# Autocorrelation attention and an adapted linear layer: transposes of the weights ahead of the query spectrum, residual add ahead of the masks, largest-weight pass last

## The chip, the cores and the metric

The kernel runs on one core of a Trainium2 chip. The metric is the device time of one execution in microseconds (us). The kernel before took 3491.23 us, the median of three runs (3490.72 to 3499.8).

## What is computed

For 8 batches of 512 positions and 2048 channels, a normalised copy of `x` is correlated along the positions with a context, channel by channel. The 12 largest lags of each channel are weighted by a softmax, and the context is summed at these lags, with positions past the end clamped to the last one. The sum is added to `x`. A linear layer with low-rank adapters follows.

```
q = layernorm(x);  k = v = ctx                    # per batch and head, along the positions
corr = ifft(fft(q) * conj(fft(k))).real           # one correlation per channel
w, idx = top_k(corr, 12);  w = softmax(w)
out = sum_i w_i * v[min(idx_i + pos, L - 1)]
x = x + out
h = layernorm(x)
y = x + h @ kernel + bias + adapters(h)
```

## The kernel before

Stage 1 does the correlation and the weighted sum as products with tables of a discrete Fourier transform. The work is cut into 32 **steps**, a step being one batch b and one group g of 512 channels; step n = 4b + g, 0 to 31. Stage 2 does the linear layer, 32 tiles of 128 rows; the change does not touch it. Between the two, all engines and all stores of stage 1 finish.

There is no scheduler. Each engine has its own written list of instructions, and engines meet only at counted semaphores, so the order of the work is the order of the calls in each engine's function `step(b, g, ...)`. The names:

- **TensorE (PE)**, L831. In the step (b, g): `q_spectrum` (L765, matmuls at L752) makes the query spectrum of the *next* step in PSUM banks 0 to 3; `transpose_w` (L783, L790) turns the sparse weights `wd` of this step into banks 4 to 7; `z_spectrum` (L774, L745) makes a context spectrum of the next step in banks 4 to 7; `weight_spectra` (L794, L752); `correlation` (L806, L815) of the next step; `v_spectrum` (L756, L745) of the step after; `output` (L819, L827) of this step in banks 4 to 7.
- **VectorE (DVE)**, L997. `corr_products_even` (L866, L867) and `corr_products_odd` (L872, L873) multiply the query spectrum, `w_rest` (L923) makes the low half of the transposed weights, `row_statistics` (L907, L909), `out_products` (L941 to L957), `top_lags` (L964 to L987) finds the lags of the next step and ends in a reciprocal (L983) and four **masks** (L987) that write `wd`, one per 128 channels. Then comes a pass over the weights of the linear layer: `largest_weight` (L884) in steps 0 to 15, the second half of `weights_rest` (L877) in steps 16 to 31. Last is the **residual add**, `add_output` (L994), four instructions, one for each bank of the output.
- **ScalarE (ACT)**: `divide_w` (L671) scales the exponentials before each mask, `normalise` (L610), then `transposed_out` (L679) copies the transposes to `wt`, and more.
- **GpSimd (POOL)**: sums and differences (L498 to L551). The **DMA queue** is SyncE's (SP): its step waits in turn for `wx_used` (L884) or `wcl_ok` (L877), then for `out_add` (L994), stores the result to `x_scratch` (L463), and loads the next residual `xv` (L429).

The waits around the change. A transpose waits for the mask of its 128 channels and, in each step but the first, for all four residual adds of the step before, since these free banks 4 to 7:

```
pe.wait_ge(out_add, 4 * n)
pe.wait_ge(w_ready, 4 * n + j + 1)
```

A part i of the query spectrum waits for mask i, since the masks free banks 0 to 3 (`w_ready`, L771). `z_spectrum` waits for `w_rest` (`wt_lo`, L779), which waits for ScalarE's copy of the transposes. The residual add waits for its bank:

```
dve.wait_ge(out_spec, 4 * n + i + 1)
```

Of the kernel before, what the change touches and what calls it, by code (L numbers as in the profile page):

```python
# [81 lines left out]
def ahead(b, g, k):  # L82

    c = (g + k) // GPB
    return (b + c if c else b), (g + k) % GPB
# [7 lines left out]
def later(b, i):  # L93

    return not (isinstance(b, int) and b == 0 and i == 0)


def build(nc, x, ctx, gateT, w, bias, lora_a, lora_bT, lora_as, lora_bsT, fwd_tab, inv_tab, eye, rank_sel, nyq_mask, fwd_pair, out):
# [11 lines left out]
    with ExitStack() as outer:  # L110
# [221 lines left out]
        with ExitStack() as st:  # L332
# [87 lines left out]
            with nc.Block() as block:  # L420
# [320 lines left out]
                def _(pe):  # L741
# [23 lines left out]
                    def q_spectrum(b, g):  # L765
                        m, k = GPB * b + g, g % 2
                        pe.wait_ge(q_lo, 2 * m + 2)
                        pe.wait_ge(v_out, 4 * m + 4)
                        for i in range(4):
                            if later(b, g):  # L770
                                pe.wait_ge(w_ready, 4 * m - 3 + i)  # L771
                            forward_pair(i, i, (qh, ql[k]), i // 2).then_inc(q_spec, 1)

                    def z_spectrum(b, g):  # L774
                        m, k = GPB * b + g, g % 2
                        pe.wait_ge(z_fold, 2 * m + 2)
                        for i in range(4):
                            if later(b, g):
                                pe.wait_ge(wt_lo, 4 * m - 3 + i)  # L779
                            src = (zs[:, 0, :], zs[:, 1, :]) if i < 2 else (cg[:, k, 2, :], cg[:, k, 3, :])  # L780
                            forward(4 + TURN[i], i, src).then_inc(z_spec, 1)

                    def transpose_w(b, g):  # L783
                        n = GPB * b + g
                        if later(b, g):
                            pe.wait_ge(out_add, 4 * n)
                        for j in range(CT):
                            pe.wait_ge(w_ready, 4 * n + j + 1)
                            for k in range(4):
                                done = nc.tensor.transpose(ps[:, 4 + TURN[k], j * P:(j + 1) * P], wd[:, j, k * P:(k + 1) * P], ident[:, :])  # L790
                                if j == CT - 1:
                                    done.then_inc(wt_spec, 1)

                    def weight_spectra(b, g, lead):  # L794
                        n = GPB * b + g
                        if lead:
                            pe.wait_ge(cprod, 4 * n + 8)
                        pe.wait_ge(wt_lo, 4 * n + 4)
                        for i in range(4):
                            forward_pair(i, (ER, EI)[i % 2], (wt[:, 0], wt[:, 1]), i // 2).then_inc(w_spec, 1)  # L800
                        if lead:
                            pe.wait_ge(z_out, 4 * n + 8)
                        for i in range(4):
                            forward_pair(4 + i, (OR, OI)[i % 2], (wt[:, 0], wt[:, 1]), i // 2).then_inc(w_spec, 1)
# [24 lines left out]
                            last.then_inc(out_spec, 1)  # L829

                    def step(b, g, more, lead):  # L831
                        if lead:
                            q_spectrum(*ahead(b, g, 1))
                        transpose_w(b, g)
                        if lead:
                            z_spectrum(*ahead(b, g, 1))
                        weight_spectra(b, g, lead)
                        if lead:
                            correlation(*ahead(b, g, 1))
                        if more:  # L840
                            v_spectrum(*ahead(b, g, 2))
                        output(b, g)
# [7 lines left out]
                    for g in range(GPB):  # L850
                        step(0, g, True, True)
# [7 lines left out]
                def _(dve):  # L859
# [57 lines left out]
                    def w_rest(b, g):  # L917
                        n = GPB * b + g
                        if later(b, g):
                            dve.wait_ge(w_spec, 8 * n)  # L920
                        for k in range(4):
                            dve.wait_ge(wt_hi, 4 * n + k + 1)
                            nc.vector.scalar_tensor_tensor(out=wt[:, 1, k, :], in0=ps[:, 4 + TURN[k], :], scalar=WSCALE, in1=wt[:, 0, k, :],  # L923
                                                           op0=ALU.mult, op1=ALU.subtract).then_inc(wt_lo, 1)
# [31 lines left out]
                        dve.wait_ge(oprod, 9 * n + 9)  # L956
                        nc.vector.tensor_tensor(op[:, 1, OI, :], mhi[:, 0, :], mhi[:, 1, :], ALU.subtract).then_inc(hi_sum, 1)  # L957

                    def top_lags(b, g):

                        m = GPB * b + g
                        dve.sem_clear(own)
                        dve.wait_ge(corr_out, 4 * m + 4)
                        nc.vector.tensor_tensor(cr[:, :, 0:HALF], eo[:, :, 0:HALF], eo[:, :, HALF:L], ALU.add).then_inc(own, 1)  # L964
                        nc.vector.tensor_tensor(cr[:, :, HALF:L], eo[:, :, 0:HALF], eo[:, :, HALF:L], ALU.subtract).then_inc(own, 1)
                        dve.wait_ge(own, 2)
                        for j in range(CT):
                            nc.vector.max(m16[:, j, 0:8], cr[:, j, :]).then_inc(own, 1)
                        for j in range(CT):
                            dve.wait_ge(own, 6 if j == 0 else j + 3)  # L970
                            nc.vector.match_replace(eo[:, j, :], m16[:, j, 0:8], cr[:, j, :], NEG).then_inc(max_ok if j == 0 else own, 1)
                        for i, j in enumerate((1, 2, 3, 0)):
                            dve.wait_ge(own, min(7 + i, 9))
                            nc.vector.max(m16[:, j, 8:16], eo[:, j, :]).then_inc(own, 1)
                        dve.wait_ge(own, 13)
                        nc.vector.memset(m16[:, :, TOPK:16], NEG).then_inc(own, 1)
                        dve.wait_ge(own, 14)
                        for j in range(CT):
                            nc.vector.match_replace(eo[:, j, :], m16[:, j, 8:16], eo[:, j, :], NEG).then_inc(top12_ok if j == 0 else own, 1)
                        dve.wait_ge(z_ok, 4 * m + 4)  # L980
                        if later(b, g):
                            dve.wait_ge(wt_spec, 4 * m)
                        nc.vector.reciprocal(rz[:, :], zsum[:, :]).then_inc(rz_ok, 1)  # L983
                        for j in range(CT):
                            dve.wait_ge(own, max(15, 14 + j))
                            dve.wait_ge(w_scaled, 4 * m + j + 1)
                            nc.vector.scalar_tensor_tensor(out=wd[:, j, :], in0=eo[:, j, :], scalar=NEG, in1=ps[:, j, :],  # L987
                                                           op0=ALU.is_le, op1=ALU.mult).then_inc(w_ready, 1)

                    def add_output(b, g):  # L990
                        n = GPB * b + g
                        for i, t in enumerate(TURN):
                            dve.wait_ge(out_spec, 4 * n + i + 1)
                            nc.vector.scalar_tensor_tensor(out=xv[:, t, :], in0=ps[:, 4 + t, :], scalar=1.0 / (WSCALE * TSCALE),  # L994
                                                           in1=xv[:, t, :], op0=ALU.mult, op1=ALU.add).then_inc(out_add, 1)

                    def step(b, g, lead, rows, convert):  # L997
                        if lead:
                            corr_products_even(*ahead(b, g, 1))
                        w_rest(b, g)  # L1000
                        if lead:
                            corr_products_odd(*ahead(b, g, 1))
                        if rows:
                            row_statistics(b, g)
                        if convert:
                            weights_rest(b, g, 0)
                        out_products(b, g, lead)
                        if lead:
                            top_lags(*ahead(b, g, 1))
                        if convert:  # L1010
                            weights_rest(b, g, 1)
                        else:
                            largest_weight(b, g)
                        add_output(b, g)

                    corr_products_even(0, 0)
                    corr_products_odd(0, 0)
                    top_lags(0, 0)
                    for g in range(GPB):
                        step(0, g, True, True, False)  # L1020
                    with dve.Fori(1, B // 2) as b:
# [400 lines left out]
```

## Time and profile before

| | us |
|---|---|
| median of three runs | 3491.23 |
| the profiled execution, its own time | 3489.25 |
| span of the profiled execution | 3487.5 |
| TensorE busy | 3292.4 (94%) |
| VectorE busy | 1981.5 (57%) |
| GpSimd busy | 1562.0 (45%) |
| ScalarE busy | 929.6 (27%) |
| last residual add of stage 1 ends | 1917.3 |

Stage 1 takes the first 1917 us and stage 2 the rest. Times in the rows are microseconds from the start of the span. A row of a timeline gives the start, the duration (of the whole run of instructions where it ends in xN), the engine, the line, the operation and its tiles; in brackets stands the time that the engine was idle just before, and what ended it. Matmuls overlap in the rows: 32 of them with a mean of 600 ns can lie in 13.9 us.

### The profile page before, as it was taken

To read this page: it belongs to the slowest core of one execution; us is meant where nothing else is said; L and a number is where in the kernel's file an instruction comes from. 1 tells how busy PE (TensorE), PEld (TensorE's weight loads), DVE (VectorE), ACT (ScalarE), POOL (GpSimd) and SP (SyncE) were. 2 spreads that over 40 slices of the span, in tenths; PEclk is the share of its full clock that TensorE was granted. 3 is DMA by queue.
4 is the path that set the end of the run, shared out by engine and by line. 5 is a ranking of instruction groups with operands and counts; after the bars stand their busy time and mean duration, and the time that the engine had idled before them with its cause. 6 is when DMAs were issued, how large, how long until landed. Compare 5 with 4: busy or idle time off the path is not lost. (4 is left out here: it accounts for less than half of the span.)

```text
span 3487.5 us, 38120 instructions
## 1 busy us (share of the span) xinstructions
PE 3292.4 (94%) x14592; PEld 1640.8 (47%) x14592; DVE 1981.5 (57%) x2768; ACT 929.6 (27%) x1559; POOL 1562.0 (45%) x727
## 2 busy tenths in 40 slices
PE   7699999999998999999996799999999999999999
PEld 4354544545444554544543344444444444444444
DVE  4388889888897998988886223232323222232322
ACT  1434344343443444444441101110111011110100
POOL 0587878878777888878864111110111101111010
PEclk9799999999999999999998899999999999999999
DMA  7133242332424243342321901111111111111110
GB/s 310 65 112 134 93 151 94 133 120 106 150 84 160 105 169 129 121 150 94 132 94 60 292 37 37 58 49 58 39 44 49 58 49 38 45 49 58 49 49 25
DMA packets 125328, 335.59 MB, mean 96 GB/s; under 512 B 7648, under 2 KB 24160, under 8 KB 108800
## 3 DMA queue, kind: packets, MB, share of 16 engines
q1 hardware_dynamic: 125184, 333.64, 26.8%
q8 instruction: 94, 1.54, 0.2%
q14 instruction: 50, 0.41, 0.0%
HBM read 245.27 MB, written 88.34 MB: 96 GB/s over the span
## 5 line engine op out<-in xcount | busy, mean ns | idle before, releaser
L1250 PE MATMUL ps<-w_hi,h_hi 128*128 128x512 f16 x2048 | 780.0, 381 | 17.9 <-issue 16.2
L1251 PE MATMUL ps<-w_lo,h_hi 128*128 128x512 f16 x2048 | 779.8, 381 | 0.0
L1252 PE MATMUL ps<-w_hi,h_lo 128*128 128x512 f16 x2048 | 779.6, 381 | 0.0
L1145 POOL TENSOR_TENSOR rp<-ve,half 128x1 f32<-128x1 f32 x32 | 17.6, 551 | 1241.9 <-DVE ve L1303 1241.9
L1357 DVE SCALAR_TENSOR_TENSOR xt<-ps,w_back,xt 128x512 f32<-128x512 f32 x128 | 96.0, 750 | 747.4 <-PE ps L1252 746.4
L827 PE MATMUL ps<-op,it 128*128 128x512 f32 x1024 | 450.3, 598 | 19.6 <-DVE op L957 19.6
L752 PE MATMUL ps<-wt,fp 128*128 128x512 f16 x1536 | 339.9, 381 | 7.1 <-ACT spo L639 4.2
L1250 PEld LDWEIGHTS ps<-w_hi,h_hi 128*128 128x128 f16 x2048 | 201.1, 98 | 258.3 <-issue 27.8
L827 PEld LDWEIGHTS ps<-op,it 128*128 128x128 f32 x1024 | 196.4, 192 | 267.9 <-issue 262.4
L1252 PEld LDWEIGHTS ps<-w_hi,h_lo 128*128 128x128 f16 x2048 | 201.1, 98 | 243.8 <-issue 3.6
L1251 PEld LDWEIGHTS ps<-w_lo,h_hi 128*128 128x128 f16 x2048 | 201.1, 98 | 229.0 <-issue 3.8
L752 PEld LDWEIGHTS ps<-wt,fp 128*128 128x128 f16 x1536 | 150.9, 98 | 201.2 <-issue 21.6
L1181 ACT ACTIVATE axT<-ps 128x128 f16<-128x128 f32 x32 | 8.9, 278 | 884.8 <-PE ps L1255 884.8
L815 PE MATMUL ps<-it,cp 128*128 128x256 f32 x1024 | 233.5, 387 | 10.0 <-DVE vlast L947 6.2
L745 PE MATMUL ps<-cg,ft 128*128 128x512 f32 x512 | 230.2, 592 | 0.0
L541 POOL TENSOR_TENSOR mr<-mr 128x1024 f32<-128x1024 f32 x64 | 151.3, 2364 | 165.6 <-DVE mr L941 165.6
L815 PEld LDWEIGHTS ps<-it,cp 128*128 128x128 f32 x1024 | 194.9, 193 | 51.7 <-DVE vlast L947 16.5
L545 POOL TENSOR_TENSOR op<-mr 128x512 f32<-128x512 f32 x64 | 205.9, 3217 | 0.0
L1149 POOL TENSOR_TENSOR xt<-xt,brow 128x2048 f32<-128x2048 f32 x32 | 144.7, 4521 | 103.9 <-ACT h L1165 84.3
L647 ACT ACTIVATE eo<-ps 128x512 f32<-128x512 f32 x128 | 76.4, 597 | 376.5 <-PE ps L815 376.5
L752 PE MATMUL ps<-qh,fp 128*128 128x512 f16 x512 | 156.0, 387 | 12.3 <-DVE wd L987 8.5
L745 PE MATMUL ps<-zs,ft 128*128 128x512 f32 x256 | 117.4, 601 | 41.1 <-DVE wt L923 41.1
(149 smaller groups left out, 5177.6 us busy)
## 6 DMA issues: line engine op xcount, KB each, us to landing
cg<-ctx SPq DMA_DIRECT2D x32, 1024.0 KB, 5.1
xg<-x SPq DMA_DIRECT2D x32, 1024.0 KB, 7.4
xv<-x SPq DMA_DIRECT2D x32, 1024.0 KB
x_scratch<-xv SPq DMA_DIRECT2D x32, 1024.0 KB, 6.2
xt<-x_scratch SPq DMA_DIRECT2D x32, 1024.0 KB, 5.0
out<-xt SPq DMA_DIRECT2D x32, 1024.0 KB, 5.3
xrow<-x SPq DMA_DIRECT2D x24, 1024.0 KB, 5.0
xrow<-w SPq DMA_DIRECT2D x16, 1024.0 KB, 9.1
```

The source lines that it names most:

```text
L541: nc.gpsimd.tensor_tensor(mr[:, 0:2, :], mr[:, 0:2, :], mr[:, 2:4, :], ALU.add).then_inc(pair_sum, 1)
L545: nc.gpsimd.tensor_tensor(op[:, 0, r, :], mr[:, 0, :], mr[:, 1, :], ALU.add).then_inc(op_sum, 1)
L647: nc.scalar.activation(eo[:, j, :], ps[:, TURN[j], :], ACT.Copy).then_inc(corr_out, 1)
L745: last = nc.tensor.matmul(ps[:, bank, :], ft[:, k, kind, :], src[k], start=(k == 0), stop=(k == 1))
L752: last = nc.tensor.matmul(ps[:, bank, :], fp[:, tab, k, kind, :], pair[val][:, 2 * part + k, :], start=(k == 0 and i == 0), stop=(k == 1 a ...
L815: last = nc.tensor.matmul(ps[:, TURN[j], h * HALF:(h + 1) * HALF], cp[:, s, j * P:(j + 1) * P], it[:, s, :], start=(i == 0), stop=(i == 1))
L827: last = nc.tensor.matmul(ps[:, 4 + t, :], it[:, s, (t % 2) * P:(t % 2 + 1) * P], op[:, t // 2, s, :], start=(s == 0), stop=(s == 3))
L1149: nc.gpsimd.tensor_tensor(xt[:, t % 2, :], xt[:, t % 2, :], brow[:, :], ALU.add).then_inc(bias_ok, 1)
L1250: nc.tensor.matmul(ps[:, c, :], h_hi[:, k, i, :], w_hi[:, i, cols], start=(i == 0), stop=False)
L1251: nc.tensor.matmul(ps[:, c, :], h_hi[:, k, i, :], w_lo[:, i, cols], start=False, stop=False)
L1252: last = nc.tensor.matmul(ps[:, c, :], h_lo[:, k, i, :], w_hi[:, i, cols], start=False, stop=(i == KT - 1))
L1357: nc.vector.scalar_tensor_tensor(out=xt[:, k, cols], in0=ps[:, c, :], scalar=w_back[:, 0:1], in1=xt[:, k, cols], op0=ALU.mult, op1=ALU.add ...
```

## The change

In PE's step the transposes of this step's weights come before the query spectrum of the next step. In VectorE's step `w_rest` comes ahead of `corr_products_even`. The residual add of step n, which was the last thing in VectorE's step, moves into `top_lags`, after the last match_replace (L979) and ahead of the reciprocal and the four masks of step n + 1. The pass over the linear layer's weights (L884 or L877) is now last. In step 31, which has no `top_lags`, the residual add comes before L877, where it came after it.

```
                     def step(b, g, more, lead):
+                        transpose_w(b, g)
                         if lead:
                             q_spectrum(*ahead(b, g, 1))
-                        transpose_w(b, g)
                         if lead:
                             z_spectrum(*ahead(b, g, 1))
...
-                    def top_lags(b, g):
+                    def top_lags(b, g, done):
...
                         for j in range(CT):
                             nc.vector.match_replace(eo[:, j, :], m16[:, j, 8:16], eo[:, j, :], NEG).then_inc(top12_ok if j == 0 else own, 1)
+                        if done:
+                            add_output(*done)
                         dve.wait_ge(z_ok, 4 * m + 4)
...
                     def step(b, g, lead, rows, convert):
+                        w_rest(b, g)
                         if lead:
                             corr_products_even(*ahead(b, g, 1))
-                        w_rest(b, g)
-                        if lead:
                             corr_products_odd(*ahead(b, g, 1))
...
                         if lead:
-                            top_lags(*ahead(b, g, 1))
+                            top_lags(*ahead(b, g, 1), (b, g))
+                        else:
+                            add_output(b, g)
                         if convert:
                             weights_rest(b, g, 1)
                         else:
                             largest_weight(b, g)
-                        add_output(b, g)
...
-                    top_lags(0, 0)
+                    top_lags(0, 0, None)
```

VectorE at the end of a step's `top_lags` and the start of the next step, in the kernel before:

```order
L979 MATCH_REPLACE eo<-m,eo 128x512 x4
L983 RECIPROCAL rz<-zsum 128x4
L987 SCALAR_TENSOR_TENSOR wd<-eo,ps 128x512 x4
L884 TENSOR_REDUCE wmax<-xrow 128x1
L994 SCALAR_TENSOR_TENSOR xv<-ps,xv 128x512 x4
L866 TENSOR_TENSOR mr<-ps,spe 128x1024
L867 TENSOR_TENSOR mi<-ps,spe 128x1024
L923 SCALAR_TENSOR_TENSOR wt<-ps,wt 128x512 x4
L872 TENSOR_TENSOR mr<-ps,spo 128x1024
```

The same place in the changed kernel (lines from 979 on are two higher there: L985 is the reciprocal, L989 the masks, L996 the residual add):

```order
L979 MATCH_REPLACE eo<-m,eo 128x512 x4
L996 SCALAR_TENSOR_TENSOR xv<-ps,xv 128x512 x4
L985 RECIPROCAL rz<-zsum 128x4
L989 SCALAR_TENSOR_TENSOR wd<-eo,ps 128x512 x4
L884 TENSOR_REDUCE wmax<-xrow 128x1
L923 SCALAR_TENSOR_TENSOR wt<-ps,wt 128x512 x4
L866 TENSOR_TENSOR mr<-ps,spe 128x1024
L867 TENSOR_TENSOR mi<-ps,spe 128x1024
L872 TENSOR_TENSOR mr<-ps,spo 128x1024
```

The residual add (L994, now L996) moved from behind the masks to ahead of the reciprocal, and L923 moved ahead of the two products of L866 and L867.

TensorE from the end of one step's output to the next step's context spectrum, in the kernel before:

```order
L827 MATMUL ps<-op,it 128x512 x16
L752 MATMUL ps<-qh,fp 128x512 x2
L752 MATMUL ps<-xg,fp 128x512
...
L790 MATMUL ps<-ident,wd 128x128 x16
L745 MATMUL ps<-zs,ft 128x512 x4
```

In the changed kernel:

```order
L827 MATMUL ps<-op,it 128x512 x16
...
L790 MATMUL ps<-ident,wd 128x128 x4
...
L752 MATMUL ps<-qh,fp 128x512 x2
L752 MATMUL ps<-xg,fp 128x512
...
L745 MATMUL ps<-zs,ft 128x512 x4
```

The transposes (L790, four per mask) now stand between the output and the 24 matmuls of the query spectrum, instead of between the query spectrum and the context spectrum.

## Rows read from the trace of the kernel before

**Rows 1.** The page: busy time of the engines.
```profile
PE 3292.4 (94%) x14592; PEld 1640.8 (47%) x14592; DVE 1981.5 (57%) x2768; ACT 929.6 (27%) x1559; POOL 1562.0 (45%) x727
```
**Rows 2.** Waits of TensorE over the whole span: total us, times, longest.
```profile
PE ps L745 <- DVE wt L923: 41.1, 31, 2.6
PE ps L790 <- DVE xv L994: 20.5, 19, 2.8
```
**Rows 3.** Timeline of TensorE, two neighbouring steps below 16.
```profile
616.81 10.52 PE L752 MATMUL ps<-wt,fp 128*128 128x512 f16 x48
...
655.05 0.59 PE L752 MATMUL ps<-qh,fp 128*128 128x512 f16 x2
...
661.46 1.96 PE L790 MATMUL ps<-ident,wd 128*128 128x128 f32 x16 [1.07 <-DVE xv L994]
664.73 3.67 PE L745 MATMUL ps<-zs,ft 128*128 128x512 f32 x8 [1.31 <-DVE wt L923]
```
**Rows 4.** Timeline of VectorE, the same stretch.
```profile
622.19 2.29 DVE L941 TENSOR_TENSOR mr<-ps,spe 128x2048 f32<-128x2048 f32 x1 [5.74 <-PE ps L752]
...
653.32 0.17 DVE L983 RECIPROCAL rz<-zsum 128x4 f32<-128x4 f32 x1
654.22 2.53 DVE L987 SCALAR_TENSOR_TENSOR wd<-eo,ps 128x512 f32<-128x512 f32 x4 [0.73 <-ACT ps L671]
656.66 2.28 DVE L884 TENSOR_REDUCE wmax<-xrow 128x2048 f32 x1
658.86 2.47 DVE L994 SCALAR_TENSOR_TENSOR xv<-ps,xv 128x512 f32<-128x512 f32 x4
```
**Rows 5.** Timeline of ScalarE, the same stretch.
```profile
655.82 2.93 ACT L610 ACTIVATE xg<-xg,nbb,rsb 128x512 f32<-128x512 f32 x4
663.20 2.06 ACT L679 ACTIVATE wt<-ps 128x512 f16<-128x512 f32 x4 [4.45 <-PE ps L790]
```
**Rows 6.** Timeline of TensorE, a step from 16 on.
```profile
1376.52 0.59 PE L752 MATMUL ps<-qh,fp 128*128 128x512 f16 x2
...
1385.20 2.38 PE L745 MATMUL ps<-zs,ft 128*128 128x512 f32 x5 [1.31 <-DVE wt L923]
```
**Rows 7.** Timeline of VectorE, the same stretch.
```profile
1374.79 0.17 DVE L983 RECIPROCAL rz<-zsum 128x4 f32<-128x4 f32 x1
...
1378.13 1.28 DVE L877 SCALAR_TENSOR_TENSOR wc<-wc,w_scale,wch 128x1024 f16<-128x1024 f32 x1
```
**Rows 8.** Timeline of TensorE, the last output of stage 1.
```profile
1899.97 16.58 PE L827 MATMUL ps<-op,it 128*128 128x512 f32 x32 [13.46 <-DVE op L957]
```
**Rows 9.** Timeline of VectorE, the add for its last bank.
```profile
1916.59 0.69 DVE L994 SCALAR_TENSOR_TENSOR xv<-ps,xv 128x512 f32<-128x512 f32 x1 [2.74 <-PE ps L827]
```
**Rows 10.** Timeline of GpSimd in step 16, after the all-reduce of the largest weight.
```profile
1053.06 2.35 POOL L498 TENSOR_TENSOR va<-cg 128x1024 f32<-128x1024 f32 x1 [7.37 <-issue]
```
**Rows 11.** Timeline of TensorE in step 16.
```profile
1066.33 6.63 PE L752 MATMUL ps<-wt,fp 128*128 128x512 f16 x24 [4.25 <-ACT spo L639]
```
**Rows 12.** Stretches: length, busy time (instructions) of PE, PEld, DVE, ACT, POOL; PEclk, DMA, GB/s.
```profile
385.00:1040.00 655.00, 626.65 (x2197) 320.12 (x2196) 563.37 (x750) 266.82 (x483) 519.71 (x244) 1.00 0.33 120
...
1047.00:1049.50 2.50, 0.19 (x2) 0.00 (x0) 2.50 (x3) 2.05 (x4) 0.00 (x0) 1.00 1.02 369
...
1865.00:1867.50 2.50, 0.08 (x1) 0.00 (x0) 2.50 (x5) 0.00 (x0) 0.00 (x0) 1.00 0.45 173
1867.50:1870.50 3.00, 2.57 (x12) 2.58 (x13) 0.37 (x1) 0.00 (x0) 0.00 (x0) 0.53 0.45 133
```
**Rows 13.** Timeline of TensorE at the start of the first step.
```profile
160.38 1.01 PE L752 MATMUL ps<-qh,fp 128*128 128x512 f16 x2 [8.46 <-DVE wd L987]
...
170.63 3.67 PE L745 MATMUL ps<-zs,ft 128*128 128x512 f32 x8 [1.18 <-DVE wt L923]
```
**Rows 14.** Timeline of the DMA queue at the end of stage 1.
```profile
1901.46 0.43 SPq L456 DMA_DIRECT2D w_pair_scratch<-wc  x1
1917.31 0.39 SPq L463 DMA_DIRECT2D x_scratch<-xv  x1
```

More of the change, by code:

```diff
@@ L831, in step @@
                     def step(b, g, more, lead):
+                        transpose_w(b, g)
                         if lead:
                             q_spectrum(*ahead(b, g, 1))
-                        transpose_w(b, g)
                         if lead:
@@ L957, in out_products, with top_lags @@
                         nc.vector.tensor_tensor(op[:, 1, OI, :], mhi[:, 0, :], mhi[:, 1, :], ALU.subtract).then_inc(hi_sum, 1)
-                    def top_lags(b, g):
+                    def top_lags(b, g, done):
                         m = GPB * b + g
@@ L979, in top_lags @@
                             nc.vector.match_replace(eo[:, j, :], m16[:, j, 8:16], eo[:, j, :], NEG).then_inc(top12_ok if j == 0 else own, 1)
+                        if done:
+                            add_output(*done)
                         dve.wait_ge(z_ok, 4 * m + 4)
@@ L997, in step @@
                     def step(b, g, lead, rows, convert):
+                        w_rest(b, g)
                         if lead:
                             corr_products_even(*ahead(b, g, 1))
-                        w_rest(b, g)
-                        if lead:
                             corr_products_odd(*ahead(b, g, 1))
@@ L1008, in step @@
                         if lead:
-                            top_lags(*ahead(b, g, 1))
+                            top_lags(*ahead(b, g, 1), (b, g))
+                        else:
+                            add_output(b, g)
                         if convert:
@@ L1013, in step @@
                             largest_weight(b, g)
-                        add_output(b, g)
                     corr_products_even(0, 0)
                     corr_products_odd(0, 0)
-                    top_lags(0, 0)
+                    top_lags(0, 0, None)
                     for g in range(GPB):
```

## The prediction

> **What bounds the kernel.** I began with the busy times: TensorE is at work 94% of the span, no other engine over 57% [rows 1]. So the time is TensorE's work plus its stops, and a change of order can only gain stops back or add new ones. Next I read TensorE's waits. Two of them are those that the change aims at: 31 waits of `z_spectrum` for `w_rest`, 41.1 us, and 19 waits of the transposes for the residual add, 20.5 us [rows 2]. Then I laid the timelines of one step side by side, to see which wait ends last.
>
> I count from the moment at which TensorE ends a step's output and could go on, 655.05 [rows 3]. Before the change it goes on at once with the query spectrum: the masks are mostly done, since VectorE came to the reciprocal at 653.32, 1.73 us ahead of the end of the output [rows 4]. While TensorE works, VectorE ends the masks, does L884 and the residual add. TensorE then stops for 1.07, transposes for 1.96, stops for 1.31 until the copy and `w_rest` are through, and begins `z_spectrum` at 664.73 [rows 3]. From 0 to `z_spectrum` that is **9.68 us**. In steps 17 to 30 the short L877 stands where L884 stood, 1.28 against 2.28 [rows 4, 7], the first stop is all but gone, and the stretch takes 1385.20 - 1376.52 = **8.68 us** [rows 6]. The query spectrum hides the work of VectorE, and that is what counts here.
>
> **What the change does to this stretch.** On TensorE the transposes now come first, so the query spectrum no longer covers anything that the masks wait for. On VectorE the four residual adds stand ahead of the masks, and the fourth add needs the last bank of the output, which is TensorE's last work before 0. So there is a closed chain with TensorE idle: output, add, reciprocal, scaling, mask, transposes. Its links:
>
> - The fourth add starts 0.04 after the row of the output ends: 1916.59 against 1899.97 + 16.58 = 1916.55 [rows 8, 9]. An output row ends 0.05 after the next matmul could start, so it starts at 0.1. VectorE is there in time: the first three adds take 3 x 0.6 from -1.73.
> - One add lasts 0.69 alone [rows 9], four in a row 2.47 [rows 4], so the next instruction starts 0.6 behind: reciprocal at 0.7.
> - Reciprocal to first mask is 654.22 - 653.32 = 0.90, ScalarE's scaling in it [rows 4]: first mask at 1.6.
> - Four masks last 2.53 [rows 4], one 0.68 (about what an add takes), so the first ends at 2.3 and the last at 4.1. TensorE follows the end of a VectorE instruction by 0.13: the adds ended at 658.86 + 2.47 = 661.33, the transposes began at 661.46 [rows 3, 4]. First transpose at 2.4, last four from 4.3.
> - Four transposes take 4 x 1.96 / 16 = 0.5 [rows 3]: they end at 4.75.
> - The query spectrum, 24 matmuls, is 5.2, half of the 10.52 that 48 like it take [rows 3]. `z_spectrum` can begin at **9.95**.
>
> Is it free to begin? ScalarE's scaling now starts near 0.9 and `normalise` follows it; scaling and `normalise` together took from 653.5 to 658.75 [rows 4, 5], so ScalarE is free at about 6.2, later than the transposes. Its copies then run to 8.3, `w_rest` follows each copy by 0.7 and 0.6 a bank, and is done at 9.4. VectorE has ended L884 by then (4.1 + 2.28 = 6.4). So **the stop of 1.31 goes**, hidden behind the query spectrum, as does the stop of 1.07; what comes is one stop of 2.4 and then 2.35 us in which 2.0 us of transposes are drip-fed by the masks.
>
> **The sum against the profiled execution (3489.25).** Steps 1 to 15: 9.95 - 9.68 = +0.27 each, 15 times, +4.1. Steps 17 to 30: 9.95 - 8.68 = +1.27 each, 14 times, +17.8. Step 16 costs nothing: behind it TensorE waits 4.25 anyway for work that comes after GpSimd's pause of 7.37 [rows 10, 11], and the largest-weight pass that starts that chain is not later: it ends at 6.4 now, where the adds ended at 6.3 before. Step 0 has no residual add ahead of it. It took 170.63 - 160.38 = 10.25 with the clock low in part of it [rows 13]; now 2.4 for the transposes, 5.2 for the query spectrum, 1 for the low clock: -1.7. Step 31 loses L877 ahead of its adds: -1.0, for the 1.28 of rows 7. At the very end L877 now stands behind the last add, and the queue waits for it before it issues two stores of weights, and only then the last store of the result, which went out with the add (L463 at 1917.31) [rows 14]: 1.28 + 2 x 0.43 = +2.1. Together +21.3, **3510.6**.
>
> Edits that I cost at nothing: `corr_products_even` starts near 9.4 instead of 6.2, but the last product ends before 14.0, as it did, and VectorE idles 5.74 before L941 anyway [rows 4]. The load of the next row (`xrow`, L448) is issued 2.5 later, after L884; its user has the same 5.7 of idle time as cover, and if that were gone the weight spectra's products would slip. From step 16 on, L877 ends near 5.4, so its stores, the wait for them, and the store and load of the residual come some 2.6 later; the user of that load (L947) runs near 27, 9 us behind the load's issue.
>
> **The clock.** This is the term that the trace does not show in this form. TensorE's granted clock was 1.00 (2.4 GHz) from 385 to 1040, with the two short stops in every step; it stayed at 1.00 in the stop of 2.61 from 1047; but in the stop of 2.8 that begins at 1865 it was 1.00 for 2.5 us and then fell, to 0.53 on average in the next 3 us, so to 0.50 (1.2 GHz) for most of them [rows 2, 12]. The new stop of 2.4 lies close to both. What a fall costs: 24 matmuls took 6.63 behind the stop of 4.25 [rows 11], 5.26 otherwise: 1.37. Some of it lies under the masks' pace here, so I take 1.3. From below it is 0 falls; from above one in each of the 29 steps, 29 x 1.37 = 40. I take two in three, 19 x 1.3 = 24.7, since the new stop is nearly as long as the one behind which the clock fell, and about twice the stops of 1.07 and 1.31 behind which it never did. That makes **3535.3** against the profiled execution, and 3537 against the median, which lies 2 above it.
>
> The Trainium skill, "TensorE: Matmul & The Clock Gate", section on psum-queue depth-cycling, says that short idles between groups of matmuls are enough to make the clock go up and down between its levels. By that rule the clock would have moved in the kernel before too, and the trace disagrees there: 1.00 over 655 us [rows 12]. If it holds for the new, longer stop, the upper end of 40 applies.
>
> **Rivals.** (1) The clock never falls: the stop of 2.61 speaks for it. Then 3510.6 + 2 = 3513. (2) Nothing to measure: the delay is swallowed where TensorE waits anyway, as in step 16, or `z_spectrum` begins up to 1 us earlier than I work out because the masks start before the fourth add is through: 3489 to 3501. Against it: TensorE has no other regular stop, and VectorE runs in order. (3) The other side, faster: VectorE comes late to the adds, not early, so that the output is already complete when it gets there. Then the masks come no later than before for TensorE, the adds cost it nothing, and both stops are gone: 1.31 in 29 steps and 1.07 in 15 are 54 us, 3437. The point from which this decides is TensorE reaching the end of the output 1.8 us earlier against VectorE. Both run from the same event, the fourth weight spectrum: VectorE needs 31.1 to the reciprocal (622.19 to 653.32), TensorE, from 616.81 + 5.2, needs 33.0 to the end of the output [rows 3, 4]. Nothing in the change shortens TensorE's 33.0. That the change doesn't do what it says is ruled out by the order of instructions above.
>
> **Numbers.** The clock falls in some steps: 0.62. It never falls: 0.24. Nothing to measure: 0.08. Faster: 0.06. A measurement of this kernel can tell about 0.3%, 10.5 us, from no change. The first two cases are slower by more than that (3513 is 22 above 3491): 0.86 slower, 0.08 the same, 0.06 faster. The range starts at 3507, below rival 1 by a link or two mis-sized by 0.2 in 29 steps, and ends at 3562: 3513 + 40 for a fall in every step and 9 for links longer by 0.3 each.
>
> **What would show it.** In the profile after: a wait of the transposes of about 2.4 us in some 30 steps, on a mask (L989) and not on the residual add; no wait of `z_spectrum` for `w_rest`; the output's end to `z_spectrum` near 9.95 in steps both below and above 16, plus 1.3 where the granted clock dips; the last add of a step (L996) starting within 0.1 of the output's end; the period of a step some 0.3 longer below 16 and 1.3 longer above. I am wrong if the transposes wait less than 2, if `z_spectrum` still waits, or if a step is shorter than before.

## The result, and the profile after

The changed kernel took **3528.46 us**, the median of four runs (3525.15 to 3537.72), against 3490.97 (3484.41 to 3499.8) for the kernel before beside it. The ratio is 1.011, with a 95% interval of 1.0079 to 1.0141: slower by 1.1%. Forecast were 3537, in a range of 3507 to 3562. The profiled execution took 3531.44 and its span is 3529.7, with a mean granted clock of 0.977 (before: 3489.25, 3487.5, 0.982).

Busy times of the engines on the page after, to be read against [rows 1]: TensorE's rows are 16.0 us longer in all. Those of the transposes grow by 20.3 (64.2 to 84.5): at the masks' pace 30 of them at 2.50 instead of 1.96 make 16.2, and the low clock makes some of them longer still. The span is 42.2 longer.

```profile
PE 3308.4 (94%) x14592; PEld 1649.6 (47%) x14592; DVE 1987.1 (56%) x2768; ACT 929.8 (26%) x1559; POOL 1555.7 (44%) x727
```

Waits of TensorE after (total, times, longest), against [rows 2]. The waits of `z_spectrum` for `w_rest` (L923, 41.1) and of the transposes for the residual add (L994, 20.5) are gone. In their place stand waits of the transposes for a mask. The second line is 11 us longer than before (19.6), and has a cause of its own, below.

```profile
PE ps L790 <- DVE wd L989: 81.2, 34, 8.4
PE ps L827 <- DVE op L957: 31.1, 3, 14.0
PE ps L752 <- ACT spo L639: 8.6, 1, 8.6
```

Timeline of TensorE after, a step below 16, against [rows 3].

```profile
644.29 13.90 PE L827 MATMUL ps<-op,it 128*128 128x512 f32 x32
660.47 2.50 PE L790 MATMUL ps<-ident,wd 128*128 128x128 f32 x16 [2.29 <-DVE wd L989]
662.80 0.59 PE L752 MATMUL ps<-qh,fp 128*128 128x512 f16 x2
...
667.98 3.60 PE L745 MATMUL ps<-zs,ft 128*128 128x512 f32 x8
```

VectorE and ScalarE in the same step, against [rows 4, 5].

```profile
656.39 2.52 DVE L996 SCALAR_TENSOR_TENSOR xv<-ps,xv 128x512 f32<-128x512 f32 x4
658.83 0.17 DVE L985 RECIPROCAL rz<-zsum 128x4 f32<-128x4 f32 x1
659.73 2.53 DVE L989 SCALAR_TENSOR_TENSOR wd<-eo,ps 128x512 f32<-128x512 f32 x4 [0.73 <-ACT ps L671]
662.17 2.28 DVE L884 TENSOR_REDUCE wmax<-xrow 128x2048 f32 x1
664.84 2.49 DVE L923 SCALAR_TENSOR_TENSOR wt<-ps,wt 128x512 f16<-128x512 f32 x4 [0.39 <-ACT wt L679]
```
```profile
661.33 2.93 ACT L610 ACTIVATE xg<-xg,nbb,rsb 128x512 f32<-128x512 f32 x4
664.15 2.05 ACT L679 ACTIVATE wt<-ps 128x512 f16<-128x512 f32 x4
```

The output's row ends at 658.19, so TensorE could go on at 658.14. From there the links are: reciprocal 0.69 (forecast 0.7), first mask 1.59 (1.6), first transpose 2.33 (2.4), query spectrum 4.66 (4.75), `z_spectrum` **9.84 (9.95)**.

The span by stretches between the starts of `z_spectrum`, after less before, in us. Clock falls and the long L953 have rows of their own and are left out of the rows above them.

| stretch | forecast | measured | what it is |
|---|---|---|---|
| start | 0 | -1.5 | the same code; the first `z_spectrum` starts at 122.9 to 126.4 in the profiles of this study |
| step 0 | -1.7 | +0.2 | see below |
| steps 1 to 15 | +4.1 | +2.7 | 54.95 in half of those without a fall, 55.12 to 55.27 in the rest, against 54.84 for most |
| steps 16 and 17 | 0 and +1.3 | +3.8 | stop of 8.61 against 4.25 |
| steps 18 to 30 | +16.5 | +14.3 | 54.95 against 53.85 at first: 1.10 each |
| clock falls | 19 x 1.3 = 24.7 | 7, 10.3 in all | steps of 55.94 to 56.65 |
| L953 in step 20 | none | +12.8 | a step of 67.77 among steps of 54.95 |
| step 31, the end, stage 2 | +1.1 | -0.4 | |
| sum | +46 | +42.2 | |

### The profile page after: what moved, and what is told of

Read it like the earlier page. It is cut to its first block and busy times, and to the rows that moved or that the text cites. A ratio compares the mean times of both kernels' runs of the same rounds, so it can differ in the third digit from the quotient of the medians.

```text
span 3529.7 us, 38120 instructions
## 1 busy us (share of the span) xinstructions
PE 3308.4 (94%) x14592; PEld 1649.6 (47%) x14592; DVE 1987.1 (56%) x2768; ACT 929.8 (26%) x1559; POOL 1555.7 (44%) x727
## 5 line engine op out<-in xcount | busy, mean ns | idle before, releaser
L545 POOL TENSOR_TENSOR op<-mr 128x512 f32<-128x512 f32 x64 | 200.8, 3137 | 0.0
L516 POOL TENSOR_TENSOR qa<-xg 128x1024 f32<-128x1024 f32 x32 | 75.1, 2347 | 211.2 <-ACT xg L610 211.2
```

The lines of the kernel that those rows point to most:

```text
L545: nc.gpsimd.tensor_tensor(op[:, 0, r, :], mr[:, 0, :], mr[:, 1, :], ALU.add).then_inc(op_sum, 1)
```

## The experiments

**Theory A** is the prediction's: the residual add ahead of the masks closes a chain (output, add, masks) with nothing of TensorE's to cover it, and the clock falls behind the stop that it makes. The rivals put the loss on TensorE's new order alone, on the place of the pass, or on the add's place with TensorE's order irrelevant. A "part" is one of the four parts of the query spectrum. The experiments ran in three groups, each with the kernel before beside it on the same chip: it took 3488.62 beside experiments 1, 5, 6 and 7, 3489.6 beside 2, 3, 10 and 12, and 3489.28 beside 4, 8, 9 and 11. Behind each measured median stand the lowest and the highest run, then the ratio to the kernel before with its 95% interval. Gains and losses in us are against the median beside it. A step's "stretch" is the time from the end of the output to the start of `z_spectrum`.

### 1. The pass last, alone

The kernel before with

```
-                        if convert: weights_rest(b, g, 1)
-                        else: largest_weight(b, g)
                         add_output(b, g)
+                        if convert: weights_rest(b, g, 1)
+                        else: largest_weight(b, g)
```

> The kernel before with one move alone: the pass over the linear layer's weights (L884 or L877) behind the residual add, nothing else. Theory A (the time goes by when TensorE may transpose, which hangs on the residual add): in steps below 16 the add ends 2.2 us earlier, the wait of the transposes for it goes, and a step falls from 54.84 to 53.85 as above 16. 15 x 1.0 = 15 us less, 2 us more at the end of stage 1: 3478 us. Rival B (the later loads behind the pass cost as much, or the order on VectorE does not matter): within 4 us of the kernel before, 3487 to 3495.

Measured: **3522.42** (3517.3 to 3531.43), 1.0096 [1.0067, 1.0125]. Both expectations missed. Here is TensorE below 16, then VectorE in a step from 16 on:

```profile
659.74 1.91 PE L790 MATMUL ps<-ident,wd 128*128 128x128 f32 x16
663.85 1.53 PE L745 MATMUL ps<-zs,ft 128*128 128x512 f32 x3 [2.20 <-DVE wt L923]
```
```profile
1274.35 2.47 DVE L994 SCALAR_TENSOR_TENSOR xv<-ps,xv 128x512 f32<-128x512 f32 x4
1276.74 3.19 DVE L877 SCALAR_TENSOR_TENSOR wc<-wc,w_scale,wch 128x1024 f16<-128x1024 f32 x1
1279.86 1.21 DVE L866 TENSOR_TENSOR mr<-ps,spe 128x1024 f32<-128x1024 f32 x1
1281.00 1.21 DVE L867 TENSOR_TENSOR mi<-ps,spe 128x1024 f32<-128x1024 f32 x1
1282.13 2.47 DVE L923 SCALAR_TENSOR_TENSOR wt<-ps,wt 128x512 f16<-128x512 f32 x4
```

The stop of 1.07 goes, but `w_rest` now stands behind the pass and two products, and the stop of `z_spectrum` grows from 1.31 to 2.20: 54.45 a step. From 16 on L877 takes 3.19 instead of 1.28 in its new place in most steps, the stop reaches 3.13 there, and these steps come to 55.4 or, with clock falls, 57.1 to 58.5.

### 2. Only L884 last

The same edit for `largest_weight` alone; L877 stays ahead of the add.

> The kernel before with only L884 moved behind the residual add; from step 16 on L877 stays ahead of it, so VectorE's order there is the old one. Theory A': the loss of the first experiment lies wholly in steps from 16 on, where L877 behind the add met GpSimd and took 3.19. Below 16 this kernel repeats the 54.45 of that experiment against 54.84 (15 times -0.4), from 16 on it repeats the 53.85 of the kernel before: 3481 to 3486. Rival: the first experiment's loss comes from L884 or from a state carried over from the steps below 16: 3500 or more.

Measured: **3489.8** (3485.7 to 3491.6), 1.0002 [0.9992, 1.0011]. Below 16 the steps repeat 54.45 except for two of 56.1 to 56.3, with a clock fall; from 16 on they take 53.86, as before. So the 33 us between this kernel and experiment 1 come from L877's place. Neither expectation came true. The gain of 3 to 8 that theory A' had is not there: two clock falls took 3.3 of it, and steps 16 and 17 are 2.8 longer than before (125.16 against 122.40), behind the pause of GpSimd that is told of below.

### 3. The pass last and `w_rest` first

Experiment 1 with the change's third edit to VectorE, TensorE's order untouched:

```
+                        w_rest(b, g)
                         if lead:
                             corr_products_even(*ahead(b, g, 1))
-                        w_rest(b, g)
-                        if lead:
                             corr_products_odd(*ahead(b, g, 1))
```

> The kernel before with two of the change's edits on VectorE and none on TensorE: the pass (L884, L877) behind the residual add, as in the first experiment, and w_rest ahead of both halves of the correlation products. Theory A' (the first experiment missed because w_rest then stood behind the pass and half of the products, so that z_spectrum waited; the place of the pass itself is a gain): steps of 53.8 to 53.9 below 16, at most 0.5 more from 16 on where L877 meets GpSimd's L516 and L517 and takes 3.2 instead of 1.3; total 3472 to 3482, below the kernel before. Rival G (moving the pass costs by itself, through the contention of L877 with GpSimd or through a later row load): from step 16 on the steps stay at 55 to 57 with clock falls, total 3500 or more.

Measured: **3468.62** (3467.61 to 3470.07), 0.9943 [0.9927, 0.996]. As theory A' had it, and 3 below its range (53.55 for most steps below 16, and 53.4 to 53.8 from 18 to 29). This is half of the change, and it is faster by 0.6%. TensorE here goes from one work to the next, and only the copy and `w_rest` are uncovered:

```profile
644.64 0.59 PE L752 MATMUL ps<-qh,fp 128*128 128x512 f16 x2
...
649.82 1.91 PE L790 MATMUL ps<-ident,wd 128*128 128x128 f32 x16
653.04 3.67 PE L745 MATMUL ps<-zs,ft 128*128 128x512 f32 x8 [1.31 <-DVE wt L923]
```

### 4. `w_rest` first, alone

> The kernel before with w_rest alone moved ahead of corr_products_even; pass, adds and TensorE's order stay. Theory A' (w_rest matters only when the pass stands behind the adds and makes the products late; here the products were done before the copies came, so VectorE merely waits): 3486 to 3493, no difference, steps 54.84 and 53.85. Rival: w_rest starts earlier here too, because it no longer has part of the products in front of it, and the stop of 1.31 shrinks: 3465 to 3480, so that the gain of the kernel with pass last and w_rest first is w_rest's alone.

Measured: **3489.08** (3487.34 to 3492.5), 0.9997 [0.9987, 1.0007]; steps of 54.85 and 53.86. As theory A' had it, this edit does nothing alone, and the pass last alone loses 34. Only together do they gain 21.

### 5. The change with TensorE's old order

`q_spectrum` ahead of `transpose_w` again, VectorE as in the change.

> The changed kernel with TensorE's order put back (query spectrum, then transposes), VectorE's order as changed. Theory A (the fourth residual add closes a chain with TensorE idle, whatever TensorE does next, since the query spectrum needs the masks too): TensorE stops 2.3 us before the query spectrum, then 5.2 and 2.0 of work and a stop of 1.3 before z_spectrum, 10.8 from the output's end: a step takes 55.9 us everywhere, 3536 us plus up to 15 for falls of the clock. Rival C (TensorE's new order is what costs, VectorE's is harmless): 3491 us or less, steps of 54.8 or 53.9.

Measured: **3579.39** (3578.17 to 3592.32), 1.0262 [1.0229, 1.0295].

```profile
678.88 0.59 PE L752 MATMUL ps<-qh,fp 128*128 128x512 f16 x2 [2.38 <-DVE wd L989]
...
684.05 1.91 PE L790 MATMUL ps<-ident,wd 128*128 128x128 f32 x16
687.27 3.24 PE L745 MATMUL ps<-zs,ft 128*128 128x512 f32 x7 [1.31 <-DVE wt L923]
```

The old order of TensorE is no cover: the query spectrum too waits for a mask, which frees its bank, so the stop is 2.38 here, and the 1.31 comes on top. Steps take 55.8 to 56.2 in a few places, as theory A had it (55.9), and 57.5 to 57.9 in the other 24, with a clock fall. The time lies 28 above the range of theory A, which allowed 15 for falls where 24 of about 1.7 make some 40: the chain was right, the number of falls was not. Rival C, that VectorE's order is harmless, falls.

### 6. The change with the adds behind the masks

TensorE's new order, `add_output(b, g)` behind `top_lags`, pass last, `w_rest` first.

> The changed kernel with the residual adds behind the masks again, still ahead of the weights' pass; TensorE's new order kept. Theory A: the masks end early, but the transposes wait for the fourth add, which ends 4.1 us behind the output's end: a stop of 4.2, then 2.0 and 5.2 of work, 11.4 to z_spectrum; steps of 56.5 us everywhere, 3553 us, and with a fall of the clock behind most stops of 4.2 up to 40 more, 3593. Rival D (the adds ahead of the masks are what costs): 3528 or less.

Measured: **3596.69** (3589.84 to 3606.54), 1.0293 [1.0266, 1.0321]. TensorE waits for the adds before it may transpose:

```profile
PE ps L790 <- DVE xv L994: 124.0, 31, 4.5
```

Nearly every step takes 57.95. Experiments 3, 5, 6 and the change form a square: the same pass and `w_rest` with neither of the other two edits 3469, with the adds ahead of the masks alone 3579, with the transposes ahead alone 3597, with both 3528. Each edit alone costs more than the two together. TensorE's new order is thus no innocent either: it costs 128 where the adds stay behind the masks, and gives 51 back where they stand ahead. The upper end of theory A's range was passed by 4. The clock fell in almost all steps, for about 1.7 each, where 40 us were allowed for falls.

### 7. Three of four parts of the query spectrum first

Experiment 3 with

```
+                            q_spectrum(*ahead(b, g, 1), range(3))
                         transpose_w(b, g)
                         if lead:
-                            q_spectrum(*ahead(b, g, 1))
+                            q_spectrum(*ahead(b, g, 1), range(3, 4))
```

> A version meant to beat both: VectorE in the order masks, residual adds, weights' pass, w_rest, products; TensorE does three of the four parts of the query spectrum, then the transposes, then the fourth part, then z_spectrum. Theory A: the adds end at 4.1 from the output's end, three parts at 3.9, transposes 4.2 to 6.2, fourth part to 7.5 and z_spectrum at 7.5 without a stop, since w_rest is a bank ahead: 2.2 less than before in 15 steps, 1.2 in 14, 50 in all: 3442 us with steps of 52.7. Rival E (w_rest comes too late behind the weights' pass, so the stop ahead of z_spectrum stays): no better than the first of these kernels, 3478.

Measured: **3444.14** (3442.16 to 3446.06), 0.9861 [0.9836, 0.9886]: faster than both kernels.

```profile
636.86 0.59 PE L752 MATMUL ps<-qh,fp 128*128 128x512 f16 x2
...
641.07 1.96 PE L791 MATMUL ps<-ident,wd 128*128 128x128 f32 x16 [0.17 <-DVE xv L996]
642.87 0.59 PE L752 MATMUL ps<-qh,fp 128*128 128x512 f16 x2
...
644.34 3.67 PE L745 MATMUL ps<-zs,ft 128*128 128x512 f32 x8
```

The time and the steps (52.64 below 16) are those of theory A. Three parts cover masks and adds, the fourth covers copy and `w_rest`. From the output's end to `z_spectrum` it is 7.48, TensorE's own work and 0.17. From 16 on L877 takes 3.20 in most steps and leaves a stop of 0.48 there.

### 8. Two parts first

> The fourth experiment (VectorE: masks, residual adds, pass, w_rest, products) with two instead of three of the four parts of the query spectrum ahead of the transposes. Theory E (what counts is how much of TensorE's own work covers VectorE's masks and adds): two parts cover 2.6 us where the adds are through at about 4.05 behind the output's end, so the transposes stop for 1.4 to 1.6, z_spectrum begins at 8.5 to 8.7 instead of 7.5, steps come to 53.7 to 53.9, no clock falls, total 3474 to 3484. Rival: the stop is swallowed by the later start of the copies or shifts elsewhere, 3444 to 3460; or it brings clock falls, 3500 or more.

Measured: **3470.55** (3470.1 to 3474.39), 0.994 [0.9923, 0.9956]; steps of 53.70, waits of the transposes for the adds of 44.8 in 30, no clock falls in these steps. The stops and steps are those of theory E, the time is 3.5 below its range. The time follows how much of TensorE's own work lies ahead of the wait: 0 parts 3597 (experiment 6), 2 parts 3471, 3 parts 3444, 4 parts 3469 (then the copy is uncovered). In the first of these nearly 50 us are clock falls, in the others there are none.

### 9. The change with two parts first

> The change, with two of the four parts of the query spectrum ahead of the transposes, so that TensorE's order no longer leaves the wait for add and masks uncovered; VectorE's order is the change's. Theory A (adds ahead of the masks make a chain that ends late whatever TensorE does: add, reciprocal, scaling, masks, then normalise, copies, w_rest at 9.3 behind the output's end): the stop of 2.3 is gone or under 0.5, but z_spectrum now waits for w_rest and begins at 9.3 to 9.5, so steps of about 54.5, no clock falls, 3500 to 3512, still slower than the kernel before. Rival E (only TensorE's order was at fault): z_spectrum begins near 7.4 to 8.7 and the time is 3445 to 3485.

Measured: **3500.86** (3498.99 to 3512.69), 1.0032 [1.0021, 1.0043]. The time is as theory A had it, one of its links is not:

```profile
652.81 0.59 PE L752 MATMUL ps<-qh,fp 128*128 128x512 f16 x2 [2.38 <-DVE wd L991]
...
655.40 1.91 PE L791 MATMUL ps<-ident,wd 128*128 128x128 f32 x16
...
659.73 3.60 PE L745 MATMUL ps<-zs,ft 128*128 128x512 f32 x8
```

The stop stays at 2.38 where it was to be gone or under 0.5, since a part waits for its mask, and `z_spectrum` doesn't wait for `w_rest`. It starts 9.35 behind the output's end, 0.49 earlier than in the change, because the transposes find all masks done and run in 1.91 instead of at the masks' pace. The clock fell in 2 steps, not in none. With the adds ahead of the masks no order of TensorE's work that was tried beats the kernel before.

### 10. The stop filled

The change, with 16 transposes of the identity in the stop, into a bank that the first of the four adds has freed:

```
                         if later(b, g):
+                            pe.wait_ge(out_add, 4 * n - 3)
+                            for j in range(16):
+                                nc.tensor.transpose(ps[:, 6, (j % 4) * P:(j % 4 + 1) * P], ident[:, :], ident[:, :])
                             pe.wait_ge(out_add, 4 * n)
```

> The change, with 16 transposes of the identity into a free bank put into TensorE's stop of 2.3 us, ahead of the wait for the masks; they are not part of the computation and the result does not change. Theory A (the stop of 2.3 is what lets the clock fall, and the rest of the change's loss is the closed chain output, add, masks, transposes): the filled stop takes the clock falls away (steps of 54.95 throughout, none of 56.5), the stretch from the output's end to z_spectrum stays 9.84, and the kernel comes to 3516 to 3520, some 10 us below the changed kernel and still 27 above the kernel before. Rival F (the long steps have another cause, such as contention on VectorE, or the filling delays the transposes): steps of 56.5 remain in some places, or all steps grow by more than 0.2, and the time is 3528 or more.

Measured: **3528.56** (3525.3 to 3530.19), 1.0116 [1.01, 1.0133], the time of the change, not the 3516 to 3520 of theory A. The steps, though, are as theory A had them and not as rival F: 54.95 for most, none above 55.6 but for the one with GpSimd's pause. The transposes still go at the masks' pace (2.50), so that pace alone doesn't make the clock fall.

```profile
653.41 1.91 PE L788 MATMUL ps<-ident 128*128 128x128 f32 x16
655.86 2.50 PE L793 MATMUL ps<-ident,wd 128*128 128x128 f32 x16 [0.54 <-DVE wd L992]
```

Its last `z_spectrum` of stage 1 starts at 1835.09, against 1859.90 in the change's profile: 24.8 less, of which 12.8 are L953, which didn't occur here, and most of the rest the falls. Stage 2, whose source is untouched, gives 18.6 back: from that start to the end of the span it takes 1688.4 instead of 1669.8, and 1669.3 to 1673.9 in all other profiles. TensorE's waits there, in this kernel and in the change:

```profile
PE ps L1255 <- issue: 18.0, 5, 3.9
PE ps L1256 <- issue: 13.1, 5, 2.9
```
```profile
PE ps L1252 <- issue: 16.6, 5, 3.8
```

A second set of five stops, 13.1 of the 18.6, has come up in the loop of stage 2 when 16 instructions were added to each step of stage 1. That it comes from where the code then lies wasn't tested. For the clock term the steps of this one profile decide, and they say that without the stop the falls don't come.

### 11. The changed kernel again

> The changed kernel once more, unaltered, for what recurs in it. If the add of one row (L953) that took 13.7 us in one step is a chance meeting of VectorE and GpSimd, it is absent here or stands in another step, and steps of 56.5 (clock falls) number 4 to 12 in other places; if it is part of the program, it stands in step 20 again with the same length. The median lies between 3520 and 3532 either way.

Measured: **3523.01** (3520.22 to 3524.86), 1.0089 [1.0073, 1.0106]. The long L953 is absent. The first five clock falls stand where they stood: 56.64, 56.46, 56.50, 55.93, 56.59 in steps 3, 7, 11, 12, 14, against 56.65, 56.46, 56.53, 55.94, 56.60. Behind step 20, where the change's profile had the long L953, they are others: 21, 26 and 30 (8 in all) where that profile has 24 and 28 (7).

### 12. L877 behind `w_rest`

Experiment 7 with the second L877 of a step moved behind the next `w_rest`. For this VectorE's loop over steps 16 to 23 is written out, a second edit, which was not run alone.

> The fourth experiment (masks, residual adds, pass, w_rest, products; three parts of the query spectrum ahead of the transposes) with the second L877 of a step moved behind the w_rest that follows it; VectorE's loop over steps 16 to 23 is written out for this. Theory A'' (in the fourth experiment L877 takes 3.20 beside GpSimd and makes w_rest late, which is the z_spectrum stop of 0.48 from step 16 on): that stop goes, steps from 16 on come to 52.6 to 52.7 instead of 53.1, total 3436 to 3440. Rival H (L877 still meets GpSimd, the store and load of the next piece start 2 us later, and the second largest wait moves to the products of the spectra): 3444 to 3455.

Measured: **3476.79** (3472.93 to 3481.89), 0.9968 [0.9958, 0.9978], a loss of 33 against experiment 7, above both expected ranges. Steps 18 to 24 take 55.4 to 56.9 instead of 52.6 to 53.2, the later ones 53.5 to 54.5 instead of 52.8 to 53.4. The stop of 0.48 goes, as expected, but up to step 23 L877 (L879 in this kernel) takes 3.19 in the new place too, beside GpSimd's L524 (from 24 on 1.28), and TensorE's weight spectra now wait for the products behind it, whose banks they need. That makes 17.9 in 14 waits; the rest of the loss was not taken apart.

```profile
1422.25 3.19 DVE L879 SCALAR_TENSOR_TENSOR wc<-wc,w_scale,wch 128x1024 f16<-128x1024 f32 x1
1425.37 1.21 DVE L868 TENSOR_TENSOR mr<-ps,spe 128x1024 f32<-128x1024 f32 x1
```
```profile
1430.03 12.22 PE L752 MATMUL ps<-wt,fp 128*128 128x512 f16 x48 [2.24 <-DVE mi L875]
```

## Why the prediction was right, and where not

**The chain was right.** Every link from the output's end to `z_spectrum` came within 0.11 of its forecast, and both old stops went. What is left of a step outside that stretch is the same in the kernels whose TensorE meets no new wait there: 54.84 - 9.68 = 45.16 before, 54.95 - 9.84 = 45.11 after, 53.55 - 8.40 = 45.15 in experiment 3, 52.64 - 7.48 = 45.16 in experiment 7. So the stretch sets the step, as the prediction took it. Its +0.27 a step was +0.11 at the least and 0.18 on average below 16, its +1.27 was +1.10. The wait that decides is that for the mask: experiment 5 shows that it doesn't go with TensorE's order, and experiment 9 that all but 0.49 of the stretch is left when that order is better. Against the same kernel with the adds behind the masks, the adds ahead cost 111 in experiment 5 (over 3) and 30 in experiment 9 (over 8), falls of the clock included.

**The clock term was mis-sized.** "I take two in three, 19 x 1.3 = 24.7" measured 7 falls and 10.3. The size of one (1.0 to 1.7) was right, the count was not: behind most of the stops of 2.29 the clock stayed at 1.00. "Two in three" was reasoned from the length of the stop alone (nearly 2.8, twice 1.07 and 1.31), and that doesn't decide: stops of 2.38 brought 24 falls in experiment 5 and 2 in experiment 9, stops of about 2.2 brought 2 in the first 15 steps of experiments 1 and 2 each. The falls come in the same steps again when the change runs again, until the long L953 shifts what follows (experiment 11). What tells a stop with a fall from one without stays open. The first two stretches are a stop and a fall behind it, the last two the stop of the step above, without one (PEclk is the last column but two):

```profile
546.00:549.00 3.00, 0.78 (x2) 0.00 (x0) 2.27 (x6) 1.38 (x3) 0.10 (x1) 1.00 0.00 0
549.00:552.00 3.00, 2.94 (x17) 2.46 (x18) 3.00 (x5) 3.00 (x5) 0.00 (x0) 0.75 0.00 0
...
658.00:661.00 3.00, 0.71 (x5) 0.42 (x4) 2.27 (x6) 1.97 (x4) 0.00 (x0) 1.00 0.00 0
661.00:664.00 3.00, 3.00 (x20) 1.92 (x19) 3.00 (x4) 3.00 (x5) 0.00 (x0) 1.00 0.00 0
```

The rule of the Trainium skill ("TensorE: Matmul & The Clock Gate", section on psum-queue depth-cycling), that short idles between groups of matmuls make the clock go up and down, holds here in part: stops of 2.3 to 2.5 did it in 7 steps, those of 1.1 and 1.3 before never.

**"Step 16 costs nothing" failed.** TensorE's stop there grew from 4.25 [rows 11] to 8.61, of which 3.0 are GpSimd's pause behind the all-reduce, 10.39 instead of 7.37 [rows 10]. The other 1.3 cost nothing: before, TensorE spent them in the wait of this step's `z_spectrum` for `w_rest`, 2.61 there and 1.31 elsewhere. The rows:

```profile
1064.73 2.34 POOL L498 TENSOR_TENSOR va<-cg 128x1024 f32<-128x1024 f32 x1 [10.39 <-issue]
```
```profile
1077.97 7.80 PE L752 MATMUL ps<-wt,fp 128*128 128x512 f16 x24 [8.61 <-ACT spo L639]
```

The pause was 7.37 and 7.56 in the two kernels whose L884 stands ahead of the residual add (the kernel before and experiment 4), and 9.76 to 11.07 in all those whose L884 is the last thing ahead of the summing-up. So the 3 us go with the place of the pass; the profile names nothing that GpSimd waits for there ("issue"), and what it is stays open.

**Step 0** was to gain 1.7. Behind its long first stop it took 169.38 - 160.15 = 9.23 to `z_spectrum`, 1.0 less than before, since the transposes now stand in the low clock and take 3.47 where 2.4 was forecast:

```profile
160.15 3.68 PE L790 MATMUL ps<-ident,wd 128*128 128x128 f32 x16 [8.37 <-DVE wd L989]
163.62 1.06 PE L752 MATMUL ps<-qh,fp 128*128 128x512 f16 x2
```

The rest was eaten by the masks, which came at 160.15, hardly earlier than before (160.38), though the run's start was 1.5 earlier.

**At the end** +1.1 was forecast and -0.4 measured. From the last `z_spectrum` to the end of the span the profiles spread over 1669.3 to 1673.9 (experiment 10 aside), so this term is too small to be read.

**The 12.8 of L953 were not foreseen**, and are no steady part of the change: absent in experiment 11. Without them and with 7 falls the sum would be 3510.6 + 10.3 + 3.8 = 3525, where the runs of experiment 11 lie (3520.22 to 3524.86). So the total of 3537 came out near in part by luck: too many clock falls in the sum stood for events that it lacked.

**The rivals.** (1) had the chain and no fall: 3513, below all runs, though with the 3.8 of step 16 it is only the 10 us of the falls away from them. (2) and (3) needed VectorE late to the adds; it was there 1.8 ahead, as worked out: the adds start at 656.39, TensorE ends at 658.14. That the change holds a gain inside it, 21 us from pass and `w_rest`, none of the cases said: without it the chain and its falls cost not 37 but 60 (3528.46 against experiment 3's 3468.62).

## What to carry to other kernels

Before a wait is moved to the front of an engine's step, look for the longest piece of that engine's own work that needs nothing from the late engine, and split it so that every wait has its share ahead of it: 3 parts before and 1 behind gave 45 us, all 4 before gave 21, none before lost 108. An edit that loses 34 alone (the pass last) and one that does nothing alone (`w_rest` first) can gain 21 together, and two that lose 111 and 128 can lose 60 together, since an instruction's price is what stands behind it in its queue: time them as a square, not one by one. A fixed rest of the step (45.1 to 45.3 here in steps 1 to 29 of every kernel but that of experiment 12, the step of GpSimd's pause, clock falls in the rest and the long L953 aside) tells at once which stretch to argue about.

## What was not expected of the hardware

An add over one partition (L953, both inputs in SBUF) took 2.1 in all steps but one, and 13.73 in step 20. VectorE and GpSimd in that step, then in the step ahead of it:

```profile
1320.59 13.73 DVE L953 TENSOR_TENSOR op<-op,vlast 1x512 f32<-1x512 f32 x1
```
```profile
1322.11 1.26 POOL L545 TENSOR_TENSOR op<-mr 128x512 f32<-128x512 f32 x1
1323.34 1.25 POOL L547 TENSOR_TENSOR op<-mi 128x512 f32<-128x512 f32 x1
...
1331.45 2.33 POOL L499 TENSOR_TENSOR cg<-cg 128x1024 f32<-128x1024 f32 x1
```
```profile
1265.64 2.10 DVE L953 TENSOR_TENSOR op<-op,vlast 1x512 f32<-1x512 f32 x1
```
```profile
1267.14 5.21 POOL L545 TENSOR_TENSOR op<-mr 128x512 f32<-128x512 f32 x1
```

Normally GpSimd's L545 takes 5.2 beside L953 and its followers; here it took 1.26, GpSimd ran on through six instructions, and VectorE's add ended within 0.6 of the last of them. TensorE's output then waited 10.89. The same length came up in experiment 6 (13.73) and experiment 9 (13.82), once each, in no other profile: 3 of 448 such adds in 14 profiles. The Trainium skill ("SBUF — State Buffer", section "SBUF: two separate sides") says that a VectorE instruction with two SBUF inputs and a GpSimd instruction that reads SBUF exclude each other for the whole instruction: the one that starts first has the port pair, the other waits. The rows agree with exclusion, as does L877 (two SBUF inputs) at 3.19 instead of 1.28 where it falls on GpSimd's L516 and L517; but the loser can wait through more than one: L953 waited through six here, and the usual L545, from 1267.14 to 1272.35, spans four VectorE instructions with two SBUF inputs (L955, L957, L964, L965). No run took one of the two away, so this cause is argued from the rows, not shown by an experiment.
